# Two transformer layers on eight cores: combine weights spread by TensorE, products in PSUM, and a moved order

## The chip, the cores and the metric

The kernel runs on all 8 NeuronCores of one Trainium2 chip. Each core has TensorE (PE in the rows, with PEld for its weight loads), VectorE (DVE), ScalarE (ACT), GpSimd (POOL) and SyncE (SP), which issues the DMAs here. The metric is the device time in microseconds of the slowest core. The cores don't exchange data: every core computes layer 0 for all 2048 tokens, then attention and experts of layer 1 for its own share of the rows.

## What is computed

The input is x, 2048 tokens of 256 numbers in fp32. Cut to what matters:

```python
xn = layernorm(x)                                    # layer 0
qp, kp = elu(q) + 1, elu(k) + 1                      # 16 heads of 16
attn = (qp @ (kp.T @ v)) / (qp @ kp.sum() + 1e-6)    # linear attention
h = silu(xn @ w_gate) * (xn @ w_up)                  # 1024 wide
h = keep_the_2_largest_of_every_4(abs(h), h)
x = x + (attn @ o_w.T + o_b) + h @ w_down
xn = layernorm(x)                                    # layer 1
a = causal_softmax_attention(xn, heads=16, d=128)
scores = softmax(xn @ Wg.T)                          # 16 experts, the best 4 within 2 of 4 groups
combine = scores where chosen, else 0
h = silu(xn @ W1[e].T) * (xn @ W3[e].T)              # 176 wide per expert
y = sum_e combine[:, e] * (h @ W2[e].T) + shared expert (352 wide, weight 1)
x = x + a + y
```

Products are made with fp32 split in two parts (hi and lo, the names w0h and w0l, xTh and xTl, and so on): every matrix product is three matmuls over `PARTS` (hi·hi, hi·lo, lo·hi). So for every PSUM result that feeds another product, ACT copies the hi part out and DVE (or POOL) subtracts it for the lo part.

## The kernel before

There are two blocks of code, `layer0` (L115) and `attention_and_outputs` (L1091), with a meeting of all engines between them. In each, every engine has its list of calls, written out by hand, which it works off in order; semaphores tie the lists together. Nothing is scheduled by a planner: the order in the text is the order on the engine, and a wait holds all that stands behind it on that engine.

**Layer 0** takes the tokens in 4 chunks of 512 (`NCH`). First come, chunk by chunk, `turn` (transposition by PE), `queries`, `keys` and `key_token_sum`. `turn(n)` writes banks 6 and 7 of PSUM and `queries(n)` banks 4 and 5 for all n. So `queries(n)` waits at L313 until DVE has read the queries before (`query_features`, L861), which wait for ACT's exponential. POOL meanwhile splits weights (`weights_lo`), adds keys (`key_sums`) and adds the output's bias (`output_bias`). ACT's `key_exp(3)` waits for `key_sums(2)` (L595).

Then come the units of the feed-forward part: `gate_up(n, i)`, i from 0 to 7, each 12 matmuls into a pair of banks. Three pairs go round in the order of the list `uses` (L128 to L138), and `bank_free` (L346) makes each use wait until the use three places before it has been read: `member(n, i)` on DVE (L877) for a gate, `divide(n)` (L915) for a `spread`, `query_lo` (L942) for second queries, `turned_lo` (L937) for a second turn. `spread(n)` (L454, 4 matmuls over 32 rows) spreads the reciprocals of the denominators over the heads; it comes after unit 7 in chunk 0 and after unit 4 in the others. `spread(0)` also waits for `zr_lo` (DVE, L1022), the split of the reciprocals. `down(n, s)` (L381) needs the kept values' lo part (`kept_lo`, L910). After each group of four units DVE works through `compare`, `count`, `keep` and `kept_lo`. `project(n)` applies the attention's output weights, `second_turn` and `second_queries` prepare layer 1 once `second_sums` (L925), `second_scale` and ACT's `second_normed` (L633) are through, and `key_fold` multiplies the queries with the key weights. In the last chunk the list of PE ends: `project(3)`, folds 0, `down(3,1)`, folds 1 and 2, `second_turn(3)` (in `uses` too), `first_scores`, `second_queries(3)`, folds 3.

**Attention** goes in 17 steps i (`scores`, `turn`, `values`, `turn_out`), in which PE's matmuls follow each other closely. The router's `logits` (L1353, 12 small matmuls into bank 5) stand in step 0. They wait for `wg_lo` (DVE, L1763), this for `wg_hi` (ACT, L1549), and this for `b_in` at 64, which counts four small DMAs, among them `tie`. DVE chooses the experts in steps 1 to 8 (`CHOICE` = 1). At step 12 (`TABLE`) PE transposes the table of combine weights, ACT copies it to `cT` (L1555), and SP writes it to the tensor `ctab` in DRAM.

**Experts**: the rows of all experts' hidden layers and of the shared one make 25 units u of 128 rows; the first 22 hold routed experts only. PE's `up(u)` (L1413) is 12 matmuls of 256 columns into one bank (the half `0:OWN` for W1, the half `OWN:2*OWN` for W3) and `down(u)`, four units later, 6. Per unit: ACT `silu(u)` (L1536); DVE multiplies by the W3 half (L1812) into `h32` in SBUF, and then by the combine weights `cst` (L1817), which SP has brought from `ctab`, repeated over the partitions, in one or two DMAs per unit (L1275); ACT `hidden_hi` (L1542) and DVE `hidden_lo` (L1754) split the product, both reading `h32`. ACT (L1526) and POOL (L1625) split the unit's weights, four units ahead, from slots that SP fills with 384 KB each (L1268).

Of the kernel before, what the change touches and what calls it, by code (L numbers as in the profile page):

```python
# [5 lines left out]
F32 = mybir.dt.float32  # L6
# [64 lines left out]
def build(nc, d, ctab, out):  # L71

    with ExitStack() as top:
# [38 lines left out]
        attention_and_outputs(nc, d, m, ctab, out, sem, sbuf)  # L112


def layer0(nc, d, m, sem, sbuf, two_typed):  # L115
# [20 lines left out]
    uses += [("key", 0, 0), ("key", 0, 1), ("key", 1, 0), ("key", 1, 1), ("key", 2, 0), ("key", 2, 1), ("turn", L, 0), ("query", L, 0),  # L136
# [3 lines left out]
    def pair(kind, n, i=0):  # L140
        return (6, 4, 2)[place_of[kind, n, i] % 3]

    with ExitStack() as st:
# [72 lines left out]
        def tiles(n):  # L216
            return slice(n * TC, (n + 1) * TC)

# [23 lines left out]
        with nc.Block() as block:  # L242
# [58 lines left out]
            def _(pe):  # L301
                def turn(n):
                    if n:
                        pe.wait_ge(xl_rdy, n * KT)
                    for k in range(KT):
                        for j in range(TC):
                            pe.wait_ge(xn_rdy, n * TC + j + 1)
                            e = nc.tensor.transpose(ps[:, 6 + k, j * P:(j + 1) * P], xn[n][:, j, k * P:(k + 1) * P], ident[:])
                        e.then_inc(xT_ps, 1)

                def queries(n):
                    if n:
                        pe.wait_ge(qf_rdy, n * KT)  # L313
                    for h in range(KT):
                        i = 0
                        for k in range(KT):
                            pe.wait_ge(xh_rdy, n * KT + k + 1)
                            pe.wait_ge(xl_rdy, n * KT + k + 1)
                            for a, b in PARTS:
                                o = OFF_Q + k * D + h * P  # L320
                                e = nc.tensor.matmul(ps[:, 4 + h, :], w[a][:, o:o + P], x[b][:, k, cols(n)], start=i == 0, stop=i == 5)
# [24 lines left out]
                def bank_free(kind, n, i=0):  # L346

                    k = place_of[kind, n, i]
                    if k == 0:
                        pe.wait_ge(xl_rdy, NCH * KT)  # L350
# [115 lines left out]
                def second_turn(n):  # L466
                    bank_free("turn", n)
# [40 lines left out]
                turn(2)  # L508
                keys(1)
                key_token_sum(0)  # L510
                queries(2)
                turn(3)
                keys(2)
                key_token_sum(1)
                queries(3)
# [14 lines left out]
                gate_up(0, 7)  # L530
                spread(0)
                down(0, 0)
# [27 lines left out]
                second_queries(L)  # L560
# [4 lines left out]
            def _(act):  # L565
# [9 lines left out]
                def input_hi(n):  # L575
                    for k in range(KT):
                        act.wait_ge(xT_ps, n * KT + k + 1)
                        nc.scalar.activation(xTh[:, k, cols(n)], ps[:, 6 + k, :], ACT.Copy).then_inc(xh_rdy, 1)

                def query_parts(n):  # L580
                    if n == 0:
                        act.wait_ge(bq_rdy, 2)
                    for h in range(KT):
                        act.wait_ge(q_ps, n * KT + h + 1)
                        nc.scalar.activation(qp[:, h, cols(n)], ps[:, 4 + h, :], ACT.Relu, bias=nbq[:, h:h + 1], scale=-1.0).then_inc(rq_rdy, 1)
# [81 lines left out]
                root(2 * TC, 3 * TC, 2)  # L667
                query_exp(0)
                key_exp(0)
                weights_hi(2)  # L670
                root(3 * TC, NT, 3)
                query_parts(1)
                input_hi(2)
                query_exp(1)
                weights_hi(3)
                key_exp(1)
                weights_hi(4)
                query_parts(2)
# [44 lines left out]
                for n in range(1, NCH):  # L723
# [10 lines left out]
                    magnitude(n, 3)  # L734
                    kept_hi(n, 0)
# [6 lines left out]
                    divided_hi(n)  # L742
# [1158 lines left out]
```

## Time and profile before

| | us |
|---|---|
| median of 3 runs | 624.58 (623.63 to 639.08) |
| the profiled execution's own time | 624.79 |
| its span on the slowest core (core 1) | 622.8 |
| spans of the other cores | 612.4 to 621.0 |
| PE busy | 561.7 (90%) |
| DVE busy | 378.1 (61%) |
| ACT busy | 296.9 (48%) |
| POOL busy | 124.9 (20%) |
| layer 0 | 0 to 281.8 |
| attention | 281.8 to 520 |
| heads and output weights | 520 to 551 |
| experts and output | 551 to 622.8 |

The span runs from the first to the last instruction of a core; the time of the profiled execution is 2.0 us longer. In the rows below, x with a number is a count of instructions. A bracket at a row's end gives the idle time ahead of it and who ended it. The ends of matmuls are modelled, so distances between their starts are to be used. The PE clock is a share of full speed: 1.00 is 2.4 GHz, 0.50 is 1.2 GHz.

### The profile page before, as it was taken

The numbers are of one execution on the slowest core, as the hardware profiler recorded it, in microseconds if no ns is written. First come the engines' busy times: TensorE is split into PE (matmuls) and PEld (weight loads), VectorE is DVE, ScalarE is ACT, GpSimd is POOL, SyncE is SP. The second block draws the span as 40 slices with busy tenths as digits, with TensorE's granted clock in tenths as the row PEclk, the third lists the DMA queues.
The fourth block names the chain that finished last, engine by engine and source line by source line (L and its number), as shares of the span: only waits on it lengthen the run. The fifth ranks groups of instructions, "written<-read, shape, count | busy, mean of one in ns | idle before, by whom it ended". The sixth has DMA issues, their size and how long they took to land.

```text
span 622.8 us, 9586 instructions; the slowest of 8 cores (612.4 to 622.8 us)
## 1 busy us (share of the span) xinstructions
PE 561.7 (90%) x3686; PEld 505.0 (81%) x3686; DVE 378.1 (61%) x718; ACT 296.9 (48%) x555; POOL 124.9 (20%) x68
## 2 busy tenths in 40 slices
PE   4898986989989989774999999999999999998786
PEld 3787866868968959764999999999999989997786
DVE  5865297597688689554345555443445453448887
ACT  2776241444364376552345443544444434764543
POOL 0069500000000001118211000000000000687663
PEclk9899996999999999978899999999999999999999
DMA  8412000000010010205001000000001000547662
GB/s 182 164 51 68 6 0 1 0 6 1 0 39 2 0 39 1 72 1 124 1 7 62 1 2 1 1 1 1 1 2 36 1 0 2 161 155 203 151 195 69
DMA packets 14335, 28.18 MB, mean 45 GB/s; under 512 B 2497, under 2 KB 7506, under 8 KB 14290
## 3 DMA queue, kind: packets, MB, share of 16 engines
q1 hardware_dynamic: 14290, 27.58, 15.9%
q8 instruction: 29, 0.48, 0.3%
q14 instruction: 16, 0.13, 0.1%
HBM read 27.03 MB, written 0.28 MB: 44 GB/s over the span
## 4 chain that ended last, share of the span: by engine, by line
PE 41%; DMA 5%; DVE 4%; issue 2%; ACT 2%; SPq 0%; DVEq 0%; ACTq 0%
PE ps L1342 16%; PE ps L1312 15%; PE ps L1330 5%; DVE qp_f L1817 2%; DMA estg<-in_wexp 2%; DMA qp_f<-in_wexp 2%; PE ps L1387 2%; PE ps L1401 2%; DMA tie<-in_tie 1%; PE ps L1350 1%; DVE qp_f L1812 1%; ACT w0h L1526 0%; PE ps L1361 0%; ACT room_r L1542 0%; ACT qp_f L1536 0%
## 5 line engine op out<-in xcount | busy, mean ns | idle before, releaser
L1632 DVE TENSOR_REDUCE mx<-ps 128x1 f32<-128x1024 f32 (+7 forms) x48 | 42.5, 910 | 104.3 <-PE ps L1312 100.3
L1625 POOL TENSOR_TENSOR w0l<-estg,w0h 128x768 fp32r<-128x768 f32 (+1 forms) x19 | 40.0, 2120 | 237.7 <-ACT w0h L1526 237.7
L1342 PE MATMUL ps<-room_r,w0h 128*128 128x256 f32 x272 | 78.2, 288 | 0.0
L1342 PE MATMUL ps<-room_r,w0l 128*128 128x256 f32 x272 | 76.9, 283 | 0.0
L1342 PE MATMUL ps<-acc_r,w0h 128*128 128x256 f32 x272 | 76.9, 283 | 0.0
L1499 ACT ACTIVATE w0h<-ps 128x512 fp32r<-128x512 f32 x68 | 37.4, 597 | 65.2 <-PE ps L1330 65.0
L1492 ACT ACTIVATE qp_f<-ps,nb 128x1024 f32<-128x1024 f32 (+7 forms) x48 | 41.2, 865 | 41.7 <-DVE nb L1642 33.5
L377 PE MATMUL ps<-xTh,w0h 128*128 128x512 f32 x128 | 51.7, 404 | 9.1 <-DVE room_f L877 4.9
L1662 DVE TENSOR_TENSOR w0l<-ps,w0h 128x512 fp32r<-128x512 f32 x68 | 43.9, 685 | 16.1 <-ACT w0h L1499 16.0
L1312 PE MATMUL ps<-xTh,room_r 128*128 128x512 f32 (+2 forms) x160 | 50.9, 377 | 1.8 <-PEq L242 1.8
L1342 PEld LDWEIGHTS ps<-room_r,w0h 128*128 128x128 f32 x272 | 52.2, 192 | 0.0
L1342 PEld LDWEIGHTS ps<-acc_r,w0h 128*128 128x128 f32 x272 | 52.1, 192 | 0.0
L1342 PEld LDWEIGHTS ps<-room_r,w0l 128*128 128x128 f32 x272 | 52.0, 191 | 0.0
L377 PE MATMUL ps<-xTl,w0h 128*128 128x512 f32 x128 | 50.1, 391 | 0.0
L397 PE MATMUL ps<-w0h,room_r 128*128 128x256 f32 x256 | 49.2, 290 | 0.9 <-DVE room_r L910 0.9
L377 PE MATMUL ps<-xTh,w0l 128*128 128x512 f32 x128 | 49.9, 390 | 0.0
L397 PEld LDWEIGHTS ps<-w0h,room_r 128*128 128x128 f32 x256 | 41.7, 197 | 1.8 <-issue 1.7
L793 POOL TENSOR_TENSOR hh_r<-hh_f,hh_r 128x1024 fp32r<-128x1024 f32 x2 | 4.8, 2406 | 180.3 <-ACT hh_r L652 180.3
L1423 PE MATMUL ps<-xoh,w0h 128*128 128x256 f32 x100 | 29.2, 292 | 10.0 <-ACT w0h L1526 8.9
L377 PEld LDWEIGHTS ps<-xTh,w0h 128*128 128x128 f32 x128 | 24.1, 188 | 17.2 <-DVE room_f L877 6.2
L1330 PE MATMUL ps<-ident,qp_f 128*128 128x128 f32 x272 | 36.8, 279 | 0.7 <-DVE w0l L1662 0.6
L397 PE MATMUL ps<-w0l,room_r 128*128 128x256 f32 x128 | 36.9, 288 | 0.0
(268 smaller groups left out, 1527.5 us busy)
## 6 DMA issues: line engine op xcount, KB each, us to landing
qp_f<-in_wexp SPq DMA_DIRECT2D x13, 384.0 KB, 4.7
estg<-in_wexp SPq DMA_DIRECT2D x12, 384.0 KB, 4.8
room_f<-in_w SPq DMA_DIRECT2D x6, 512.0 KB, 4.1
estg<-in_wv SPq DMA_DIRECT2D x4, 512.0 KB, 9.7
estg<-in_wo SPq DMA_DIRECT2D x4, 512.0 KB, 4.3
acc_f<-in_x SPq DMA_DIRECT2D x3, 512.0 KB, 11.4
cst<-ctab SPq DMA_DIRECT2D x11, 128.0 KB, 3.4
room_f<-in_w SPq DMA_DIRECT2D x4, 256.0 KB, 6.4
```

Source lines behind the costliest of these rows:

```text
L377: e = nc.tensor.matmul(ps[:, pair("gate", n, i) + g, :], w[a][:, o:o + P], x[b][:, k, cols(n)], start=c == 0, stop=c == 5)
L397: e = nc.tensor.matmul(ps[:, t // 2, (t % 2) * D:(t % 2 + 1) * D], hs[a][:, j, t * P:(t + 1) * P], w[b][:, o:o + D], start=s == 0 and t % ...
L1312: e = nc.tensor.matmul(flat(a, a + w), place(qk[x], j, g)[:, k, :], xT[y][:, k, tok:tok + w], start=n == 0, stop=n == 5 and not ends, skip ...
L1330: e = nc.tensor.transpose(ps[:, turned(c), k * P:(k + 1) * P], pr[i % 2][:, t * P:(t + 1) * P], ident[:])
L1342: e = nc.tensor.matmul(ps[:, 6 + u % 2, 0:D], pt[a][:, t, :], xn[b][:, t - at, :], start=t == at and k == 0, stop=t == at + j and k == 2)
L1387: e = nc.tensor.matmul(ps[:, head_bank(h), 0:OWN], wv[a][h][:, k * HD:(k + 1) * HD], oT[b][h // 8][:, k, :, h % 8 * R:(h % 8 + 1) * R], st ...
L1423: e = nc.tensor.matmul(ps[:, bank(u), z * OWN:(z + 1) * OWN], ring[a][u % RING][:, c + k * P:c + (k + 1) * P], xo[b][:, k, :], start=i == ...
L1492: nc.scalar.activation(pr[i % 2][:, a:b], flat(a, b), ACT.Exp, bias=nb[:, i % 2, k:k + 1], scale=SCALE, accum_out=rs[:, i, x:x + 1]).then_ ...
L1499: nc.scalar.activation(pth[:, c * TC:(c + 1) * TC, :], ps[:, turned(c), :].rearrange("p (t x) -> p t x", x=P), ACT.Copy).then_inc(pt_hi, 1)
L1625: nc.gpsimd.tensor_tensor(b, staged(k), a.bitcast(F32), ALU.subtract).then_inc(w_lo, 1)
L1632: nc.vector.tensor_reduce(mx[:, i % 2, x:x + 1], flat(a, b), AX.X, ALU.max).then_inc(mx_rdy, 1)
L1662: nc.vector.tensor_tensor(ptl[:, c * TC:(c + 1) * TC, :], ps[:, turned(c), :].rearrange("p (t x) -> p t x", x=P), pth[:, c * TC:(c + 1) * ...
```

## The change

1. **Experts.** The table of combine weights stays in the core. PE's transposition puts experts 0 to 7 in rows 0 to 7 and 8 to 15 in rows 32 to 39; ACT takes its hi part `cTh`, DVE its lo part `cTl` (at step 12, ahead of DVE's `lo(12, 0)`; PE's `turn(12, 1)` now waits for it). A new input `sel` (64 rows by 1408, loaded during attention, copied by ACT at step 11) says which expert a hidden row belongs to. `spread_weights(u)` multiplies 8 rows of `sel` with `cTh` and `cTl`, 2 matmuls of 256 columns, into the half of the bank that `silu(u)` has read. They are issued in the middle of `up(u + 1)`. DVE multiplies silu's result first with that half and then with the W3 half, and leaves the product in PSUM; `hidden_hi` and `hidden_lo` read it there. ACT has `hidden_hi(u - 1)` ahead of `silu(u)`. The tensor `ctab` and the DMAs of `cst` are gone.
2. **Spreads of layer 0.** `spread(0)` comes after `down(0, 0)`; `spread(n)` comes after unit 1 of its chunk. `divide(n)` moves forward with it on DVE, `divided_hi(n)` on ACT. In chunk 0 `divide(0)` comes after `count(1)`.
3. **Queries' banks.** The first turn and the queries of a chunk share one pair, 6 and 7 for even chunks, 4 and 5 for odd ones. `queries(n)` no longer waits for the queries before; `turn(n)`, from n = 2, waits for those of n - 2. The first phase's calls on ACT, DVE and POOL are reordered: both roots stand ahead of the first exponential, `output_bias(0)` and `(1)` come first on POOL, ACT's `weights_hi(7)` comes behind `key_exp(3)`.
4. **Tail of layer 0.** `second_turn(3)` uses banks 0 and 1, comes ahead of fold (2, 1) and waits for the last sums; `second_queries(3)` comes ahead of `first_scores`. DVE does `second_scale(3)` ahead of `key_lo(4)`; ACT's table load for the exponential comes behind `key_weights_hi(3)`.
5. **Logits.** `wg` has a semaphore of its own. The logits stand in step 1, the choice starts in step 2.

```diff
@@ spreads and banks
-            if i == (4 if n else 7):
+            if i == (1 if n else 7):
                 uses.append(("spread", n, 0))
+        def input_pair(n):
+            return 4 if n % 2 else 6
-                    if n:
-                        pe.wait_ge(xl_rdy, n * KT)
+                    if n >= 2:
+                        pe.wait_ge(qf_rdy, (n - 1) * KT)
                 def queries(n):
-                    if n:
-                        pe.wait_ge(qf_rdy, n * KT)
@@ PE's list in layer 0
-                spread(0)
                 down(0, 0)
+                spread(0)
                 for n in range(1, NCH):
                     gate_up(n, 0)
                     gate_up(n, 1)
+                    spread(n)
                     gate_up(n, 2)
...
-                    gate_up(n, 4)
-                    spread(n)
-                    for i in range(5, NI0):
+                    for i in range(4, NI0):
...
                 key_fold(2, 0)
+                pe.wait_ge(o_add, NCH)
+                second_turn(L)
                 key_fold(2, 1)
-                second_turn(L)
-                pe.wait_ge(o_add, NCH)
+                second_queries(L)
                 pe.wait_ge(qk_lo, NH // 2)
                 pe.wait_ge(m["c_bf"], 2)
                 first_scores(nc, m)
-                second_queries(L)
@@ logits
-                    if i == 0:
+                    if i == 1:
                         logits()
-                        act.wait_ge(b_in, 64)
-                        nc.scalar.activation(wgh[:], wg[:], ACT.Copy).then_inc(wg_hi, 1)
+                        act.wait_ge(wg_in, 16)
+                        nc.scalar.activation(wgh[:], wg, ACT.Copy).then_inc(wg_hi, 1)
@@ experts on PE
+                def spread_weights(u):
+                    if u == 0:
+                        pe.wait_ge(sel_rdy, 1)
+                        pe.wait_ge(cT_lo, 1)
+                    pe.wait_ge(sg_rdy, u + 1)
+                    r, c = u // SELU * ZB, u % SELU * P
+                    for i, table in enumerate((cTh, cTl)):
+                        e = nc.tensor.matmul(ps[:, bank(u), 0:OWN], sel[r:r + EG, c:c + P], table[r:r + EG, :], start=i == 0, stop=i == 1,
+                                             skip_group_check=True)
+                    e.then_inc(c_ps, 1)
...
-                        pe.wait_ge(h_rdy, u - HBANKS + 1)
+                        pe.wait_ge(h_lo, u - HBANKS + 1)
                     for z, c in enumerate((W1, W3)):
+                        if z and 0 < u <= ROUTED:
+                            spread_weights(u - 1)
@@ experts on ACT
-                    act.wait_ge(hc_rdy, u + 1)
+                    act.wait_ge(h_rdy, u + 1)
...
-                    nc.scalar.activation(hh[:, u % HSLOTS, :], h32[:, u % 3, :], ACT.Copy).then_inc(h_hi, 1)
+                    nc.scalar.activation(hh[:, u % HSLOTS, :], ps[:, bank(u), OWN:2 * OWN], ACT.Copy).then_inc(h_hi, 1)
@@ experts on DVE
-                    nc.vector.tensor_tensor(h, sg[:, u % 2, :], ps[:, bank(u), OWN:2 * OWN], ALU.mult).then_inc(h_rdy, 1)
+                    if u < ROUTED:
+                        dve.wait_ge(c_ps, u + 1)
+                        nc.vector.tensor_tensor(a, a, ps[:, bank(u), 0:OWN], ALU.mult).then_inc(sgc_rdy, 1)
+                        dve.wait_ge(sgc_rdy, u + 1)
+                    nc.vector.tensor_tensor(h, a, h, ALU.mult).then_inc(h_rdy, 1)
                     if u:
                         hidden_lo(u - 1)
-                    dve.wait_ge(h_rdy, u + 1)
-                    dve.wait_ge(cw_in[u % CSLOTS], 16 * combine_loads(u))
-                    nc.vector.tensor_tensor(h, h, cst[:, u % CSLOTS, :], ALU.mult).then_inc(hc_rdy, 1)
```

Where the order moves: **PE, middle of one `up(u)` in the experts' loop**. Before:

```order
L1423 MATMUL ps<-xol,w0h 128x256
L1423 MATMUL ps<-xoh,w0l 128x256
L1423 MATMUL ps<-xoh,w0h 128x256
L1423 MATMUL ps<-xol,w0h 128x256
L1423 MATMUL ps<-xoh,w0l 128x256
L1423 MATMUL ps<-xoh,w0h 128x256
L1423 MATMUL ps<-xol,w0h 128x256
L1423 MATMUL ps<-xoh,w0l 128x256
```

and now, with the 2 new matmuls of the unit before between the six of W1 and the six of W3:

```order
L1427 MATMUL ps<-xoh,w0h 128x256
L1427 MATMUL ps<-xol,w0h 128x256
L1427 MATMUL ps<-xoh,w0l 128x256
L1412 MATMUL ps<-cTh,sel_r 128x256
L1412 MATMUL ps<-cTl,sel_r 128x256
L1427 MATMUL ps<-xoh,w0h 128x256
L1427 MATMUL ps<-xol,w0h 128x256
L1427 MATMUL ps<-xoh,w0l 128x256
L1427 MATMUL ps<-xoh,w0h 128x256
```

Nothing else moves there; the 2 matmuls are added in 22 of the 25 units.

**DVE, the same loop.** Before, two units: silu's result by the W3 half (L1812), the split of the unit before (L1754), the combine weights from SBUF (L1817):

```order
L1754 TENSOR_TENSOR room_r<-qp_f,room_r 128x256
L1817 TENSOR_TENSOR qp_f<-qp_f,cst 128x256
L1812 TENSOR_TENSOR qp_f<-qp_f,ps 128x256
L1754 TENSOR_TENSOR room_r<-qp_f,room_r 128x256
L1817 TENSOR_TENSOR qp_f<-qp_f,cst 128x256
L1812 TENSOR_TENSOR qp_f<-qp_f,ps 128x256
```

Now, two units: both products stand ahead of the split, and all three read one operand in PSUM:

```order
L1821 TENSOR_TENSOR qp_f<-qp_f,ps 128x256
L1823 TENSOR_TENSOR ps<-qp_f,ps 128x256
L1761 TENSOR_TENSOR room_r<-ps,room_r 128x256
L1821 TENSOR_TENSOR qp_f<-qp_f,ps 128x256
L1823 TENSOR_TENSOR ps<-qp_f,ps 128x256
L1761 TENSOR_TENSOR room_r<-ps,room_r 128x256
```

**PE, end of chunk 0 in layer 0.** Before, L377 is the last unit, L463 `spread(0)`, L397 `down(0, 0)`:

```order
L377 MATMUL ps<-xTl,w0h 128x512
L377 MATMUL ps<-xTh,w0l 128x512
L463 MATMUL ps<-w0h,hdb 128x512
L463 MATMUL ps<-w0l,hdb 128x512
L463 MATMUL ps<-w0h,hdb 128x512
L463 MATMUL ps<-w0l,hdb 128x512
L397 MATMUL ps<-w0h,room_r 128x256
L397 MATMUL ps<-w0l,room_r 128x256
L397 MATMUL ps<-w0h,room_r 128x256 x2
```

Now `down(0, 0)` (L401) ends, `spread(0)` (L467) follows, then the first unit of chunk 1 (L381):

```order
L401 MATMUL ps<-w0l,room_r 128x256
L401 MATMUL ps<-w0h,room_r 128x256
L467 MATMUL ps<-w0h,hdb 128x512
L467 MATMUL ps<-w0l,hdb 128x512
L467 MATMUL ps<-w0h,hdb 128x512
L467 MATMUL ps<-w0l,hdb 128x512
L381 MATMUL ps<-xTh,w0h 128x512
L381 MATMUL ps<-xTl,w0h 128x512
L381 MATMUL ps<-xTh,w0l 128x512
```

The spread and the down have changed places.

## Rows read from the trace of the kernel before

**Rows 1.** waits of PE: us in total, times, longest us

```profile
PE ps L1423 <- ACT w0h L1526: 8.9, 7, 2.1
...
PE ps L463 <- DVE w0l L1022: 7.9, 1, 7.9
PE ps L1361 <- DVE wgl L1763: 6.1, 1, 6.1
PE ps L377 <- DVE room_f L877: 4.9, 3, 1.7
PE ps L377 <- DVE qp_f L915: 4.2, 3, 1.4
PE ps L471 <- DVE w0l L947: 4.0, 1, 4.0
PE ps L321 <- DVE qp_f L861: 2.9, 1, 2.9
PE ps L342 <- DVE room_f L865: 2.2, 1, 2.2
```

**Rows 2.** stretches: us; busy PE, PEld, DVE, ACT, POOL; PEclk, DMA share, GB/s

```profile
98.60:104.00 5.40, 5.36 (x20) 4.54 (x21) 5.40 (x7) 0.77 (x1) 0.00 (x0) 0.50 0.00 0
294.50:302.00 7.50, 7.50 (x30) 6.81 (x31) 3.12 (x9) 1.20 (x2) 4.63 (x5) 0.50 0.03 11
310.00:520.00 210.00, 209.64 (x1486) 192.24 (x1484) 98.32 (x224) 95.74 (x212) 4.79 (x2) 1.00 0.03 9
551.00:620.00 69.00, 58.00 (x455) 55.32 (x454) 57.57 (x76) 34.65 (x74) 43.90 (x24) 1.00 0.55 148
```

**Rows 3.** span of another core and mean granted clock

```profile
core 2: 612.4 us, clock 0.983
```

**Rows 4.** waits of all engines: the one ahead of the last keys

```profile
ACT room_f L597 <- POOL ksum_f L784: 3.7, 1, 3.7
```

**Rows 5.** timeline of DVE (start us, us, line, op) ahead of the first spread

```profile
89.53 2.49 DVE L910 TENSOR_TENSOR room_r<-hh_f,room_r 128x512 fp32r<-128x512 f32 x4
```

**Rows 6.** timeline of DVE in chunk 1: members 3 and 4

```profile
122.00 0.69 DVE L877 TENSOR_TENSOR hh_f<-sg_f,ps 128x512 f32<-128x512 f32 x1 [3.10 <-PE ps L377]
...
135.36 0.69 DVE L877 TENSOR_TENSOR room_f<-sg_f,ps 128x512 f32<-128x512 f32 x1
```

**Rows 7.** timeline of ACT in chunk 1: second normalisation of four tiles

```profile
138.77 2.08 ACT L633 ACTIVATE acc_f<-acc_f,nb,rstd 128x256 f32<-128x256 f32 x4 [1.27 <-DVE nb L932]
```

**Rows 8.** timeline of DVE in the last chunk: kept_lo ahead of down(3,1)

```profile
246.62 2.50 DVE L910 TENSOR_TENSOR room_r<-room_f,room_r 128x512 fp32r<-128x512 f32 x4
```

**Rows 9.** timeline of PE around spread(1), between full-height matmuls

```profile
130.00 0.39 PE L377 MATMUL ps<-xTh,w0l 128*128 128x512 f32 x1
130.32 0.49 PE L463 MATMUL ps<-w0h,hdb 32*128 32x512 f32 x1
...
131.77 0.40 PE L377 MATMUL ps<-xTl,w0h 128*128 128x512 f32 x1
132.00 0.39 PE L377 MATMUL ps<-xTh,w0l 128*128 128x512 f32 x1
```

**Rows 10.** chain that ended last, attention begins: start us, us, what

```profile
284.18 8.42 DMA tie<-in_tie
...
294.48 2.70 PE ps L1361 x12
...
304.14 5.81 PE ps L1342 x48
```

**Rows 11.** timeline of DVE in the experts' loop

```profile
572.26 0.42 DVE L1812 TENSOR_TENSOR qp_f<-qp_f,ps 128x256 f32<-128x256 f32 x1 [1.12 <-ACT qp_f L1536]
572.60 1.52 DVE L1754 TENSOR_TENSOR room_r<-qp_f,room_r 128x256 fp32r<-128x256 f32 x1
574.05 2.08 DVE L1817 TENSOR_TENSOR qp_f<-qp_f,cst 128x256 f32<-128x256 f32 x1
```

**Rows 12.** timeline of POOL in the same stretch

```profile
572.03 3.81 POOL L1625 TENSOR_TENSOR w0l<-estg,w0h 128x768 fp32r<-128x768 f32 x2 [2.42 <-ACT w0h L1526]
```

More of the change, by code:

```diff
@@ L68, with build @@
 PARTS = ((0, 0), (0, 1), (1, 0))
-def build(nc, d, ctab, out):
+def build(nc, d, out):
     with ExitStack() as top:
@@ L140, in pair @@
     def pair(kind, n, i=0):
+        if kind == "turn" and n == L:
+            return 0
         return (6, 4, 2)[place_of[kind, n, i] % 3]
@@ L507, in _ @@
                 queries(1)
[L508 to L515, printed above, removed]
+                for n in range(1, L):
+                    keys(n)
+                    turn(n + 1)
+                    key_token_sum(n - 1)
+                    queries(n + 1)
                 keys(3)
@@ L1023, in _ @@
                 compare(1)
+                count(1)
                 divide(0)
-                count(1)
                 divided_lo(0)
@@ L1036, in _ @@
                     kept_lo(g)
+                    divide(n)
                     member(n, 2)
@@ L1046, in _ @@
                     member(n, 5)
-                    divide(n)
+                    divided_lo(n)
                     member(n, 6)
-                    divided_lo(n)
                     member(n, 7)
@@ L1063, in _ @@
                 second_sums(L)
-                key_lo(4)
-                key_lo(5)
                 second_scale(L)
-                for h in range(6, 12):
+                for h in range(4, 8):
                     key_lo(h)
                 turned_lo(L)
+                for h in range(8, 12):
+                    key_lo(h)
                 query_lo(L)
@@ L1154, in attention_and_outputs @@
         estg = sbuf(st, "estg", [P, STAGED, WC], F32)
-        cT32 = sbuf(st, "cT32", [P, MT, P], F32)
-        cT = sbuf(st, "cT", [P, OWN], F32)
-        cst = sbuf(st, "cst", [P, CSLOTS, OWN], F32)
+        with nc.sbuf_tensor("cT32", [P, MT, P], F32, side="left") as cT32:
+            pass
+        cTl = sbuf(st, "cTl", [P, MT, P], FR)[:].rearrange("p t x -> p (t x)")
+        cTh = sbuf(st, "cTh", [P, OWN], FR)
+        with nc.sbuf_tensor("sel_f", [P, SELU * P], F32, side="left") as sel_f:
+            pass
+        sel = sbuf(st, "sel_r", [P, SELU * P], FR)
+        bo1, wg = sel_f[:, 4 * OWN:4 * OWN + D], sel_f[:, 5 * OWN:5 * OWN + KT * E].rearrange("p (k e) -> p k e", k=KT)
         bv = sbuf(st, "bv", [P, NH], F32)
-        bo1 = sbuf(st, "bo1", [P, D], F32)
-        wg = sbuf(st, "wg", [P, KT, E], F32)
         wgh = sbuf(st, "wgh", [P, KT, E], FR)
         wgl = sbuf(st, "wgl", [P, KT, E], FR)
-        cb = sbuf(st, "cb", [P, MT, E + 1], F32)
+        cb = sbuf(st, "cb", [P, MT, E], F32)
         tie = sbuf(st, "tie", [P, E, E], F32)
@@ L1868 @@
     i = np.arange(P)
+    sel = np.zeros((2 * ZB, 8 * INTER1), np.float32)
+    for k in range(2):
+        sel[k * ZB + np.arange(8 * INTER1) // INTER1, np.arange(8 * INTER1)] = 1.0
     shared = {
-        "w0": w0, "bq0": g["L0_attn_q_b"].reshape(KT, P).T,
+        "sel": sel, "w0": w0, "bq0": g["L0_attn_q_b"].reshape(KT, P).T,
         "bkv0": np.concatenate([g["L0_attn_k_b"], g["L0_attn_v_b"]]), "bo0": g["L0_attn_o_b"],
@@ L1895 @@
     out = nc.dram_tensor("out", (OWN // P, P, D), F32, kind="ExternalOutput").ap()
-    ctab = nc.dram_tensor("ctab", (E + 1, OWN), F32, kind="Internal").ap()
-    build(nc, aps, ctab, out)
+    build(nc, aps, out)
     r = run_bass_kernel_spmd(nc, maps, core_ids=list(range(CORES)))
```

147 lines of the change are left out of this document (72 added, 75 removed).

## The prediction

> **What bounds the kernel now.** I read the waits of PE first, then the stretches, then the timelines at each wait. In attention PE is busy for 209.64 of 210 us at full clock [rows 2], so nothing there can be gained. The other stages lose time in single waits of PE: 7.9 us ahead of `spread(0)` (L463), 6.1 us ahead of the logits (L1361), 4.9 + 4.2 us in three chunks (L377), 4.0 us ahead of the second turn of the last chunk (L471), 2.9 and 2.2 us in the first phase (L321, L342), and 8.9 us in the experts' loop (L1423) [rows 1]. Behind a long wait the clock of PE stood at 0.50 (1.2 GHz): for 5.4 us behind `spread(0)`, for 7.5 us behind the logits [rows 2]. So a long wait costs its length and about half of such a stretch.
>
> The experts take 69.0 us, 25 units at 2.76 us. PE has 18 matmuls of 256 columns per unit. Where PE is packed, 48 of them take 5.81 us [rows 10], 0.121 each. The 450 take 54.5 us, so about 14 us of the stage are waits, a few matmuls of the own order and the end. The cause stands in the loop's timelines: while POOL splits weights from 572.03 for 3.81 us [rows 12], DVE's L1812, which reads one operand in PSUM, takes 0.42 us, but L1754 and L1817, with both inputs in SBUF, take 1.52 and 2.08 us [rows 11]. That holds up `hidden_hi`, this the copies of weights on ACT, and these PE.
>
> The profiled execution took 624.79 us, with a span of 622.8; the median is 624.58, so both are one level, and I add and subtract on 624.8. All times below that begin "now" are worked out in the old clock of the profile.
>
> **Experts: +0.3 us.** DVE's three operations now read PSUM, so each should take 0.42 us whatever POOL does; L1812's row is the nearest [rows 11]. `hidden_hi` and `silu` are under 0.45 us each, weights on ACT under 0.9, POOL 1.9 per unit [rows 12]. The loop from spread to spread is product, product, `hidden_hi`, `silu` with their hand-overs: 4 × 0.42 plus some 0.4, about 2.1 us. PE's own work is more than that, so PE sets the pace. Its 2 new matmuls cost 0.24 us by length. But they use 8 rows of the array, and the nearest operation shows what going into and out of a part of the rows costs: from the start at 130.00 to the start at 132.00 there are 7 intervals with the four 32-row matmuls of `spread(1)` inside [rows 9]. They take 2.00 us. Seven at the undisturbed 0.23 (131.77 to 132.00) are 1.61. So a visit costs 0.39 us beyond its matmuls. A spread unit then takes 2.18 + 0.24 + 0.39 = 2.81 us. The sum: 450 × 0.121 = 54.5, 22 visits at 0.63 = 13.9, own order and first waits about 0.9, against 69.0 now: 69.3. The bounds of the visit are 0.24 (nothing for the change of rows) and 0.63; I take 0.63, since it is read from the same kind of matmul. By 0.24 the stage would take 60.7 and the gain be 8.3 us.
>
> A rule of the Trainium skill would make the visit cheap. In "TensorE: Matmul & The Clock Gate", part 3 on packing small matmuls, weight loads into another row group are pulled ahead of matmuls still in flight. By it the visit would cost about its 0.24 us. The same skill, "TensorEngine Tiling (Array Packing)", key properties, says that changing the tiling mode drains the engine, which would speak against the change. The trace sides with the second: its 0.39 us are an interval that nothing was waited for.
>
> What hides nothing here: `cst`'s DMAs vanish, 128 KB a unit beside 384 KB of weights, but with DMA at a share of 0.55 [rows 2] they weren't the limit.
>
> **Logits: -9.0 us.** The chain holds the load of `tie` (284.18, 8.42 us), then the logits at 294.48 and the first `values` at 304.14 [rows 10]. Now ACT copies `wg` as soon as it has landed, and the logits wait for nothing in step 1. PE's work between is two turns (0.9), 6 scores of 512 columns (1.4), two turns, 6 scores. From 288.25, with some 0.5 us for DVE's maxima and `lo(0, 0)`, which now set the turns, `values` begins at 293.5: 10.6 earlier. That is the wait of 6.1, 2.7 us of logits, and the rest the half clock. The logits come back in step 1 at full clock, 1.3 us, and DVE's copy of them may hold PE for 0.3. Bounds: 6.1 - 0.3 (the clock doesn't recover) and 10.6.
>
> **`spread(0)` and chunk 1: -6.8 us.** `kept_lo(0)` ends at 92.0 [rows 5]; PE is free at 90.7, so `down(0, 0)` runs from 92.1 to 97.9 instead of behind the spread. The spread follows at 98.5, the first unit at 99.6 (before: 107.9). Some of the 8.3 us goes again. `spread(1)` in its new place waits for `divide(0)`, which now stands behind `compare(1)` and `count(1)`: until 106.2. Unit 2 waits for `member(1, 0)`, behind `divided_lo(0)`: until 109.3. Unit 3 ends at 118.15 instead of 121.9: -3.7. Then the chunk's own waits: member 4 ends 14.1 us after unit 3's end (122.00 to 136.05) [rows 6]. Before, only 12.9 us of PE's work lay between, and unit 6 waited 1.7, unit 7 for `divide` 1.4. Now unit 6 waits for member 3, only unit 7 for member 4, with 14.7 us of work ahead. Late next is the second turn: ACT's last normalised tile comes 4.8 us after member 4 (140.85) [rows 7], PE is there after 3.6, and the turn ends 1.0 us later than its work asks. So a chunk gains 3.1 - 1.0 = 2.0, and chunk 1 another 1.1, as its spread has already run: -3.1.
>
> **Chunks 2 and 3: -3.9 us**, 1.95 each by the same working.
>
> **Tail of layer 0: -1.1 us.** `kept_lo(7)` ends at 249.1 [rows 8], and DVE's list from member 4 to it is as long as before. PE, now 10.7 us early, waits for it: `down(3, 1)` begins 7.8 us early, behind a wait of 3.3 us instead of 0.9 (-2.9 of the gain). A wait of that length lowers the clock: 1.8 us by the half of a stretch of 3.5 us. Behind it, from the end of `down(3, 1)` to folds 3 it was 21.9 us; now it is 16.0: sums and statistics 4.0, own rows landed 4.9, normalisation 7.0, turn 7.6, its split 9.8, second queries 12.7, `first_scores` 15.5, queries' split 16.0. The wait of 4.0 us (L471) [rows 1] and its slow clock shrink to waits of 2.3 and 1.0. The balance is 5.8 - 2.9 - 1.8.
>
> **First phase: -1.1 us.** The wait of 2.9 us (L321) [rows 1] and its slow stretch go, since the queries have their own banks. But the last key sum waits for `key_exp(3)`, and this for POOL's `key_sums(2)` (3.7 us on ACT [rows 4]), whose chain is no shorter. It gains only that `weights_hi(7)` moved behind it, so that POOL doesn't hold DVE's `key_features(3)`. Bounds: 0 and 2.9 + 2.2.
>
> **Table: +1.1 us.** At step 12 `turn(12, 1)` now waits for DVE's `cTl` (0.45 us), which stands behind 1.3 us of maxima. ACT's copy of `sel` at step 11, 1.5 us by its length, lies in 2.7 us of idle time ahead of the first `hi`.
>
> **Sum.** -1.1 - 6.8 - 3.9 - 1.1 - 9.0 + 1.1 + 0.3 = -20.5: 604.3 us. Core 2 is at 612.4 [rows 3]; it waited less for the logits and gains less, so the cores come closer, and the slowest isn't another one.
>
> **The rivals.**
> - *The visits cost only their matmuls:* 0.24 instead of 0.63, 596 us. For it: nothing but that 256 columns aren't 512. Against: [rows 9]. The page on TensorE gives this case. 0.15.
> - *Layer 0 gives its gains back:* new waits of 2 to 3 us (last keys, `spread(1)`, `down(3, 1)`, turn 3) lower the clock each time, as behind those of [rows 2]: three more stretches of about 5 us at half clock, +7 us, 611 us. 0.15.
> - *The experts' loop is bound by hand-overs:* each of the five steps needs 0.2 us more than I count, 3.15 us a unit, +8.5, 613 us. For it: PE, ACT and DVE now pass the unit in a circle within one unit's time. 0.07.
> - *Slower than before:* PE waits for `silu` in the middle of `up`, and `silu` stands behind the copy of weights on ACT. If that copy waits for its DMA in most units, all that is behind it in PE's list is held as well. At 4.5 us a unit that gives 648 us. It decides from 4.1 us on (20.8 us of other gains and 12.5 for 2% over 25 units, on 2.76). Against: DMA has 0.45 of its time free [rows 2] and loses a quarter of its bytes. 0.03.
>
> **How the numbers follow.** The forecast, 604.3, has 0.60; its own range is 598 to 610, from the logits' bound (+3.2), the first phase (+1.1, -4.0) and 2 to 3 us in layer 0. The whole range, 594 to 613, takes in 596, 611 and half of 613. Two per cent, about what a measurement of this kernel can tell from no change, is 612.1: faster 0.60 + 0.15 + 0.09 + 0.03 = 0.87, slower 0.02, the same 0.11.
>
> **What would show it.** Experts: starts around L1412 with 0.6 us more per unit than 18 × 0.121, DVE's three operations at 0.42, PE without waits on L1526, the stage 68 to 71 us. Logits: no wait over 1 us between 282 and the first `values`, 11.5 us after attention's begin. `spread(0)`: waits of 1.4, 0.5, 0.7 and 2.0 us in place of 7.9. Tail: a wait of about 3 us ahead of `down(3, 1)`. Wrong it would be above all if a visit costs far less or more than 0.63 us: 0.1 us of it is 2.2 us of the time.

## The result, and the profile after

The changed kernel took 620.14 us (median of 4 runs, 618.80 to 640.65) against 624.77 us before: a ratio of 0.9925, interval 0.9897 to 0.9953. So it is 0.75% faster, under the 2% below which the forecast counts it as the same. The forecast was 604.3, with a range of 594 to 613. In every one of these four runs at least one pair of cores ran at a granted clock that the other cores didn't have, while three of the four of the kernel before had none (by their times: in all later runs with such a pair it took 634 us or more).

Spans and clocks of all cores of the changed kernel:

```profile
core 0: 613.4 us, clock 0.978
core 1: 605.0 us, clock 0.992
core 2: 610.4 us, clock 0.980
core 3: 608.0 us, clock 0.983
core 4: 618.4 us, clock 0.937
core 5: 617.3 us, clock 0.941
core 6: 607.1 us, clock 0.986
core 7: 610.1 us, clock 0.986
```

Core 1, on whose rows the forecast stands, went from 622.8 to 605.0, and with 2.0 us around the span that is 607. But core 0 takes 8.4 us more, and the pair 4 and 5 another 5.0. The stretches of core 4 and then of core 1 (columns as in [rows 2]):

```profile
82.00:242.00 160.00, 158.70 (x803) 136.58 (x803) 124.99 (x217) 73.31 (x122) 0.00 (x0) 0.81 0.03 9
310.00:500.00 190.00, 188.90 (x1350) 173.90 (x1349) 89.10 (x208) 87.18 (x192) 4.81 (x2) 1.00 0.03 8
```

```profile
82.00:242.00 160.00, 151.83 (x865) 129.46 (x863) 133.74 (x235) 76.73 (x127) 2.42 (x1) 0.99 0.03 9
```

Core 4 is held at 0.81, neither of the two levels of [rows 2], for 160 us, and then gets the full clock back although attention is denser. Starts of its 128x512 matmuls lie 0.263 us apart instead of 0.227.

The waits of PE on core 1 answer to [rows 1]:

```profile
PE ps L346 <- DVE room_f L868: 4.8, 2, 2.4
PE ps L401 <- DVE room_r L913: 4.6, 2, 3.1
PE ps L476 <- ACT acc_f L634: 3.9, 12, 1.4
...
PE ps L381 <- DVE hh_f L880: 1.8, 1, 1.8
PE ps L337 <- DVE room_f L857: 1.4, 1, 1.4
```

The waits of 7.9, 6.1, 4.0 us and all those of the experts are gone. A wait of 3.1 us stands ahead of `down(3, 1)`, as forecast. Not forecast is the first phase: `key_token_sum` (L346) waits twice for the keys' features, 2.4 us each time, where it waited once for 2.2 us before (L342 in [rows 1]). The stages, in us, worked out from the starts of PE's blocks in the timelines of all cores with the full grant, that is without a stretch at 0.81 (8 before, 6 after; a core's mean clock is then above 0.965):

| stretch, to the start of | forecast | core 1 | mean of full-grant cores |
|---|---|---|---|
| `values` of layer 0 (70.9 to 72.2; mean 69.5 to 75.8) | -1.1 | +1.3 | **+6.2** |
| second queries of chunk 0 | -6.8 | -5.5 | -5.7 |
| `down(3, 1)` (chunks 2, 3 and the new wait) | -1.0 | -0.6 | -0.7 |
| first scores of attention | -4.0 | -4.6 | -4.2 |
| first `values` of attention | -10.6 | -10.6 | -7.8 |
| experts (logits in step 1, table) | +2.7 | +2.2 | +2.3 |
| the end | +0.3 | -0.1 | +1.0 |
| sum | -20.5 | -17.8 | -8.8 |

The experts' loop, PE's timeline around a visit on core 1:

```profile
562.08 0.28 PE L1427 MATMUL ps<-xol,w0h 128*128 128x256 f32 x1
562.20 0.28 PE L1427 MATMUL ps<-xoh,w0l 128*128 128x256 f32 x1
562.41 0.38 PE L1412 MATMUL ps<-cTh,sel_r 8*128 8x256 f32 x1
562.63 0.27 PE L1412 MATMUL ps<-cTl,sel_r 8*128 8x256 f32 x1
562.84 0.39 PE L1427 MATMUL ps<-xoh,w0h 128*128 128x256 f32 x1
563.06 0.28 PE L1427 MATMUL ps<-xol,w0h 128*128 128x256 f32 x1
```

From 562.20 to 563.06 there are 0.86 us with 4 intervals, of which two of 0.12 belong to the neighbours: a visit costs 0.62 us, forecast 0.63. A unit takes 2.77, forecast 2.81. DVE's operations there (L1821, L1823 and L1761, which answer to [rows 11]), while POOL works:

```profile
568.05 0.42 DVE L1821 TENSOR_TENSOR qp_f<-qp_f,ps 128x256 f32<-128x256 f32 x1 [1.56 <-PE ps L1412]
568.51 0.43 DVE L1823 TENSOR_TENSOR ps<-qp_f,ps 128x256 f32<-128x256 f32 x1
568.85 0.42 DVE L1761 TENSOR_TENSOR room_r<-ps,room_r 128x256 fp32r<-128x256 f32 x1
```

### The profile page after: what moved, and what is told of

It is laid out like the page before. It is cut to its first block, busy times and chain, and to the rows that moved or that the text cites. A ratio compares the mean times of both kernels' runs of the same rounds, so it can differ in the third digit from the quotient of the medians.

```text
span 618.4 us, 9605 instructions; the slowest of 8 cores (605.0 to 618.4 us)
## 1 busy us (share of the span) xinstructions
PE 587.9 (95%) x3730; PEld 527.4 (85%) x3730; DVE 347.3 (56%) x716; ACT 296.7 (48%) x554; POOL 123.0 (20%) x67
## 4 chain that ended last, share of the span: by engine, by line
PE 49%; POOL 1%; DVE 1%; DMA 1%; ACT 1%; issue 1%; DVEq 0%; ACTq 0%; SPq 0%; POOLq 0%
PE ps L1332 16%; PE ps L1302 15%; PE ps L1427 6%; PE ps L1320 5%; PE ps L1437 3%; PE ps L1412 2%; POOL w0l L1631 1%; PE ps L1340 1%; DMA estg<-in_wo 1%; PE ps L1378 1%; PE ps L1392 1%; DVE mx L1638 0%; PE ps L1306 0%; ACT w0h L1530 0%; DVE w0l L1668 0%
## 5 line engine op out<-in xcount | busy, mean ns | idle before, releaser
L381 PE MATMUL ps<-xTh,w0h 128*128 128x512 f32 x128 | 56.9, 444 | 1.1 <-DVE hh_f L880 1.1
L401 PE MATMUL ps<-w0h,room_r 128*128 128x256 f32 x256 | 53.4, 307 | 2.6 <-DVE room_r L913 2.6
L381 PE MATMUL ps<-xTl,w0h 128*128 128x512 f32 x128 | 55.8, 436 | 0.0
L381 PE MATMUL ps<-xTh,w0l 128*128 128x512 f32 x128 | 55.8, 436 | 0.0
L401 PEld LDWEIGHTS ps<-w0h,room_r 128*128 128x128 f32 x256 | 46.1, 220 | 3.3 <-issue 3.2
L401 PE MATMUL ps<-w0l,room_r 128*128 128x256 f32 x128 | 39.1, 305 | 0.0
L1320 PEld LDWEIGHTS ps<-ident,qp_f 128*128 128x128 f32 x272 | 31.2, 140 | 6.1 <-issue 3.1
L381 PEld LDWEIGHTS ps<-xTh,w0h 128*128 128x128 f32 x128 | 28.1, 219 | 8.0 <-DVE hh_f L880 1.6
```

What stands on the lines that cost most here:

```text
L381: e = nc.tensor.matmul(ps[:, pair("gate", n, i) + g, :], w[a][:, o:o + P], x[b][:, k, cols(n)], start=c == 0, stop=c == 5)
L401: e = nc.tensor.matmul(ps[:, t // 2, (t % 2) * D:(t % 2 + 1) * D], hs[a][:, j, t * P:(t + 1) * P], w[b][:, o:o + D], start=s == 0 and t % ...
L1320: e = nc.tensor.transpose(ps[:, turned(c), k * P:(k + 1) * P], pr[i % 2][:, t * P:(t + 1) * P], ident[:])
```

## The experiments

Two questions stood open: what lost 7 us in the first phase, and what brings the 0.81. Ten experiments were run, one of them the changed kernel again. Two neighbouring cores with a stretch at 0.81 are called a held pair below. I compare cores with the full grant with each other, and beside them the cores with one stretch at 0.81 (mean clock 0.925 to 0.96). Mean spans over all runs, cores in brackets:

| kernel | full grant | one stretch of 0.81 | pairs held, of all | its runs, us |
|---|---|---|---|---|
| before (same chip) | 618.8 (148) | 632.4 (57) | 38 of 112 | 622.2 to 674.4 |
| `l0_old` | 614.1 (18) | 628.2 (14) | 7 of 16 | 620.6 to 635.5 |
| `l0_new` | 612.4 (58) | 620.8 (22) | 11 of 40 | 617.7 to 627.4 |
| `spreads_old` | 613.1 (62) | 627.5 (14) | 9 of 40 | 618.2 to 648.8 |
| `after_again` | 608.5 (42) | 618.8 (8) | 11 of 32 | 616.1 to 666.4 |
| `first_old` | 604.0 (20) | 615.3 (8) | 6 of 16 | 609.3 to 653.5 |
| `hi_early` | 604.8 (22) | 615.6 (10) | 5 of 16 | 618.0 to 622.8 |
| `bias_late` | 603.6 (2) | 612.7 (30) | 15 of 16 | 616.5 to 619.4 |
| `both_moved` | 603.2 (2) | 611.1 (46) | 23 of 24 | 614.7 to 619.0 |
| `full_rows` | 593.4 (2) | 602.8 (46) | 23 of 24 | 606.8 to 608.5 |
| `wait_back` | 606.2 (28) | 617.7 (36) | 18 of 32 | 617.1 to 623.6 |

The last two ran on another chip, where the kernel before had 618.5 (48) and 631.1 (28), and 20 of 44 pairs held.

### The halves and the parts

**`l0_old`** joins the function `layer0` of before with the new `attention_and_outputs`; **`l0_new`** is the other way round.

> Layer 0 of the kernel before, attention and experts of the changed one. In the changed kernel's profile cores 4 and 5 run at a granted clock of 0.81 from 82 to 242 us, the other six don't, and every timed run had one such pair of cores (mean clock 0.936 to 0.941). Theory A (the first phase sets it off: its new waits of 2.4 and 1.4 us ahead of 82 us): no pair here; time = 624.8 - 9.0 (logits) + 1.1 (table) + 0.3 (experts) = 617.2. Theory B (layer 0 without its long waits is too dense, whichever edit took them out): no pair here either, 617.2. Theory C (the pair has nothing to do with layer 0's order; the changed experts or chance bring it): a pair at 0.94 again, 625 or more.

> Layer 0 of the changed kernel, attention and experts of the kernel before. Theories A and B: the pair at 0.81 is there (mean clock of two cores near 0.94), so that pair's attention begins about where it did before, and the time is 622 to 628. Theory C: no pair; the time is 624.8 - 12.9 (the sum of layer 0's terms) = 611.9.

Layer 0 alone is worth -6.4 us, attention and experts alone -4.7 (both 618.8 less the full-grant mean); both together -10.3. The prediction's terms give -12.9 and -7.6, so both halves fell short of it. Pairs were held in both, and in the kernel before, so theories A and B fall as to where the 0.81 comes from: it needs none of the changed parts. In `l0_new` it began at 36 us, in the changed kernel at 82.

**`first_old`**: the first phase of before, everything else new.

```diff
-                        pe.wait_ge(qf_rdy, (n - 1) * KT)
+                        pe.wait_ge(xl_rdy, n * KT)
...
-                e = nc.tensor.matmul(ps[:, input_pair(n) + h, :], ...
+                e = nc.tensor.matmul(ps[:, 4 + h, :], ...
```

> The changed kernel with the first phase as before (banks 4 and 5 for all queries, the old lists of PE, ACT, DVE and POOL up to the first unit). Theory A: no pair at 0.81, time 604.3 + 1.1 = 605.4, up to 608. Theory B: the pair stays, 619 to 621. Theory C: the pair comes with the experts, 619 to 621.

Its full-grant cores take 604.0 against 608.5: the change of the first phase, forecast at -1.1, costs 4.5 us. One run without a held pair took 609.26, the others 617.8 to 653.5 with held pairs.

**`spreads_old`**:

```diff
-                down(0, 0)
                 spread(0)
+                down(0, 0)
...
-                    spread(n)
                     gate_up(n, 2)
...
                     gate_up(n, 4)
+                    spread(n)
```

On DVE and ACT, `divide` and `divided_hi` move back with them.

> The changed kernel with spread(0) ahead of down(0, 0) and spread(n) behind unit 4, as before; so the wait of 7.9 us ahead of the first spread is back. Theory A: the pair at 0.81 is there, since it begins at 82 us, ahead of that wait: its slow clock hides part of the waits, 622 to 630. Theory B: the wait breaks the dense stretch, no pair, 604.3 + 10.7 = 615. Theory C: the pair is there, 622 to 630.

Four of ten runs had no held pair (618.2 to 620.3), the others had, so the wait of 7.9 us doesn't keep it off either. The moved spreads are worth 613.1 - 608.5 = 4.6 us, not the 10.7 of forecast: part is lost behind the new waits of chunk 1, and 1.5 us in the tail. Core 0 of the changed kernel in chunk 1:

```profile
112.00:122.00 10.00, 7.63 (x23) 5.44 (x22) 7.63 (x13) 5.76 (x10) 0.00 (x0) 0.73 0.00 0
```

The tail of `spreads_old` takes 26.8 us from `down(3, 1)` to the scores, 1.5 less than in the changed kernel.

### The first phase

In the changed kernel's core 0, DVE's second norm (L845) and POOL's additions of the bias (L792), which now stand first on POOL:

```profile
22.86 5.38 DVE L845 TENSOR_SCALAR room_f<-acc_f,mv,rstd 128x256 f32<-128x256 f32 x4
```

```profile
21.70 4.80 POOL L792 TENSOR_TENSOR acc_f<-acc_f,bo 128x1024 f32<-128x1024 f32 x2 [21.25 <-DMA resid<-in_heads]
...
62.33 1.79 POOL L782 TENSOR_TENSOR w0l<-room_f,w0h 128x512 fp32r<-128x512 f32 x1 [2.83 <-ACT w0h L570]
...
68.76 2.36 POOL L787 TENSOR_TENSOR ksum_f<-ksum_f,room_f 128x1024 f32<-128x1024 f32 x1
```

Two things are to be seen. The four norms take 5.38 us beside POOL's 4.80 (5.4 to 5.5 on cores 0, 3 and 6; on the other five, core 1 among them, they start later beside the same additions and take 2.1). And POOL later waits 2.83 us for the copy `weights_hi(7)`, which ACT now does behind the last exponential, so that the key sums start at 68.76 and PE waits for them. Four kernels followed.

> The changed kernel once more, beside the kernel before on one chip. So far every one of its four runs had a pair of cores with 0.81 for 160 us; on the chip of the last four kernels 14 of 18 runs of the kernel before had one too. Theory D (which pair is held at 0.81, and whether, has nothing to do with the kernel): runs without such a pair occur in both kernels; the changed one then takes 613.4 (its slowest core at full grant) + 2.0 = 615.4, give or take 1.5, the one before 622 to 625. Theory E (the changed order provokes it): no run of the changed kernel is without a pair at 0.94 or less, while some of the kernel before are.

**`bias_late`** puts POOL's list back:

```diff
-                output_bias(0)
-                output_bias(1)
                 weights_lo(2)
...
                 weights_lo(5)
-                output_bias(2)
+                output_bias(0)
```

> The changed kernel with POOL's list as before: the additions of the output's bias stand behind the splits of weights again, not at the front. Theory F (two bias additions on POOL, 4.8 us from 21.7, slow DVE's second norm of four tiles from 1.4 to 5.4 us, and that delays the first phase): the norm takes 1.4 us; on cores with the full clock the last values of layer 0's first part start 2 to 4 us earlier than the 75.8 us of the changed kernel, and the core's span is 606 instead of 609. Theory G (the splits of weights, late on ACT behind the exponentials, delay POOL's last key sums and so PE): the norm is fast again, but PE still waits for the key sums and drops to half clock; the values at 75, the span 608.

**`hi_early`** puts three copies on ACT back:

```diff
+                weights_hi(4)
                 query_parts(2)
...
+                weights_hi(6)
                 query_parts(3)
                 query_exp(3)
-                weights_hi(6)
-                key_exp(3)
                 weights_hi(7)
+                key_exp(3)
```

> The changed kernel with ACT's weight copies 4, 6 and 7 ahead of the query steps and of the last key exponential, as before. Theory G: POOL's last key sums come by 4 us or more earlier, PE's wait of 1.6 us for them and the half clock behind it go; the values at 71 to 72, the span 605. Theory F: the norm still takes 5.4 us; the values at 74 to 75, the span 608.

**`both_moved`** is both at once.

> Both at once: the new banks and turns of the first phase with the old places of POOL's bias additions and ACT's weight copies. If F and G hold together, the whole loss of the first phase goes: values at 68.5 to 70 on cores with the full clock (70.0 with the whole first phase as before), span 602 to 604. A run without a pair at 0.81 takes 606 to 608, and this is the fastest version. If the shared banks themselves cost something, the values stay at 71 or later.

`after_again`: two of eight runs had no held pair, 616.13 and 616.84, against 622.2 to 625.3 for the five of the kernel before without one. So E falls, and this is the change's worth at full grant: 616.5 against 623.7, 7.2 us or 1.2%.

`bias_late`, core 6, DVE's norm with POOL elsewhere:

```profile
22.01 1.38 DVE L845 TENSOR_SCALAR room_f<-acc_f,mv,rstd 128x256 f32<-128x256 f32 x4
```

F holds as to the norm: 1.38 instead of 5.38 us. (No core of this profile had the full grant at the `values`, so these can't be compared.) Moved alone, the additions also bring POOL's last key sums forward, to 63.08 on this core, and leave PE a wait of 0.5 us for them:

```profile
63.08 2.39 POOL L787 TENSOR_TENSOR ksum_f<-ksum_f,room_f 128x1024 f32<-128x1024 f32 x1
```

The Trainium skill, "SBUF — State Buffer", section "SBUF: two separate sides", has this rule: when an operation of DVE uses both of its ports, or has two inputs in SBUF, it shares a pair of ports with GpSimd, and the pair goes whole to whoever comes first. The 5.38 us beside POOL's 4.80 agree with it; which mode the norm ran in, no run here shows.

`hi_early`, core 0: the key sums on POOL, and PE and clock at 66 to 80 us beside those of the changed kernel's core 0:

```profile
61.59 2.36 POOL L787 TENSOR_TENSOR ksum_f<-ksum_f,room_f 128x1024 f32<-128x1024 f32 x1
```

```profile
66.00:80.00 14.00, 14.00 (x93) 11.16 (x93) 5.18 (x10) 5.20 (x9) 1.54 (x2) 1.00 0.01 2
```

```profile
66.00:80.00 14.00, 12.36 (x53) 10.29 (x52) 2.98 (x7) 3.75 (x7) 8.66 (x5) 0.76 0.02 5
```

The middle fence is `hi_early`, the last the changed kernel. G holds too: layer 0's `values` start at 70.6 (mean of the full-grant cores) instead of 75.8, and the spans fall to 604.8, though the norm on this core still takes 4.25 us. The wait for the sums was only 1.6 us; behind it the clock is at half for some 6 us. Which move costs more isn't shown: either one taken back alone brings the key sums early enough, and the spans at full grant are 603.6 for `bias_late` (two cores only) and 604.8 for `hi_early`, against 603.2 for both at once, so the two costs don't add up. In `both_moved` the two cores with the full grant start their `values` at 67.2, earlier than the 69.5 of before: the new first phase does gain, once its two costs are gone. Of this only 0.8 us reach the end of the span (603.2 against the 604.0 of `first_old`, on two cores).

### The held pairs

In `both_moved` 23 of 24 pairs were held at 0.81, in the profiled run from 32 us on, and in `bias_late` 15 of 16, against a third in the kernel before. In both PE's longest wait from 12 to 32 us is 1.3 us. **`wait_back`** adds a single wait to `both_moved`:

```diff
                 def queries(n):
+                    if n == 1:
+                        pe.wait_ge(qf_rdy, KT)
```

> The version with both lists moved back, with one wait put back on PE: the queries of chunk 1 wait for DVE's features of chunk 0, as in the kernel before. In that version 22 of 24 pairs of cores ran at 0.81 from 32 to 192 us, in the versions with a wait of 2 to 4 us of PE ahead of 30 us only 1 or 2 pairs of four per run, from 62 us on or later. Theory L (PE without a wait from 8 to 32 us brings the 0.81, a wait ahead of it keeps it off): a wait of about 3 us at 22.5 and half clock to 28, and 0 to 2 pairs a run at 0.94; cores with the full grant end at 603 to 605, those with 0.81 at 615 to 618. Theory M (something else in that version brings it): still 3 or 4 pairs a run at 0.94 from 32 us.

Core 0 of `both_moved`, then core 0 of `wait_back`, at 22 to 30 and 34 to 66 us:

```profile
22.00:30.00 8.00, 6.45 (x43) 5.47 (x42) 7.12 (x16) 7.91 (x11) 2.52 (x1) 1.00 0.01 3
34.00:66.00 32.00, 32.00 (x154) 28.14 (x152) 13.19 (x17) 19.85 (x26) 28.77 (x12) 0.81 0.17 58
```

```profile
22.00:30.00 8.00, 4.07 (x11) 3.24 (x12) 6.23 (x15) 5.46 (x6) 2.54 (x1) 0.57 0.01 4
34.00:66.00 32.00, 30.45 (x166) 26.75 (x164) 15.20 (x19) 22.63 (x28) 27.49 (x12) 1.00 0.19 58
```

The wait came out at 5.8 us, not 3:

```profile
25.93 0.80 PE L327 MATMUL ps<-xTh,w0h 128*128 128x512 f32 x1 [5.76 <-DVE qp_f L866]
```

With it, 18 of 32 pairs were held instead of 23 of 24, more than L expected; in the profiled run one pair, from 68 us on and not from 32. `full_rows` below, whose first phase is that of `both_moved`, had 23 of 24 pairs held on the same chip as `wait_back`, so it isn't the chip. L holds as to the begin at 32 us in the profiled run, and only in part as to the number. But the kernel got slower, 621.68 against 615.28: held cores take 617.7 us here, and 611.1 in `both_moved`, where the stretch begins earlier. The two were run on different chips, so this last comparison leans on the kernel before, whose cores are alike on both (618.8 and 618.5).

### The visit's 0.38 us

**`full_rows`** is `both_moved` with a spread over all 128 rows. Of the array's rows all but 8 multiply by zero.

```diff
-                        e = nc.tensor.transpose(ps[:, CT, t * P:(t + 1) * P], cT32[:, t, :], ident[:])
+                    for g in range(2): ...
+                            e = nc.tensor.transpose(ps[:, CT, g * OWN + t * P:g * OWN + (t + 1) * P], cT32[:, t, g * ZB:g * ZB + P], ident[:])
...
-                        e = nc.tensor.matmul(ps[:, bank(u), 0:OWN], sel[r:r + EG, c:c + P], table[r:r + EG, :], ...
+                        e = nc.tensor.matmul(ps[:, bank(u), 0:OWN], sel[:, c:c + P], table[:, g:g + OWN], ...
```

> The version with both lists moved back, and the spread of the combine weights over all 128 rows of the array instead of 8: the table of weights stands twice, once with experts 0 to 7 in rows 0 to 7, once with experts 8 to 15 there, all other rows zero, and the selection matrix has 128 rows. 2 matmuls of 256 columns as before. Theory H (the 0.38 us by which a visit goes beyond its two matmuls is the change between 128 and 8 rows): starts around the spread lie 0.12 apart, a unit takes 2.40 instead of 2.77 us, the stage 63.7 instead of 71.8, the whole 8 us less than the version it is built on: 607. Theory I (it is the price of the other operand, or of entering another bank half, whatever the rows): a unit stays at 2.77, the time at 615. Theory K (PE gets faster, but the circle of silu, two products and hidden_hi then sets the pace): 2.5 to 2.7 us a unit with waits of PE ahead of the spread.

PE around the same place on core 4:

```profile
561.71 0.28 PE L1429 MATMUL ps<-xoh,w0l 128*128 128x256 f32 x1
561.83 0.28 PE L1414 MATMUL ps<-cTh,sel_r 128*128 128x256 f32 x1
561.95 0.28 PE L1414 MATMUL ps<-cTl,sel_r 128*128 128x256 f32 x1
562.06 0.28 PE L1429 MATMUL ps<-xoh,w0h 128*128 128x256 f32 x1
```

All starts lie 0.12 apart: a visit costs 0.24 us, a unit 2.39, and the stage 64.4 us instead of 71.8. H holds; only the stage is 0.7 us longer than it said. The Trainium skill's rule in "TensorEngine Tiling (Array Packing)", key properties, that a change of the tiling mode drains the engine, agrees with the 0.38 us. The Trainium skill's rule that the prediction sets against it ("TensorE: Matmul & The Clock Gate", part 3, weight loads into another row group) doesn't bear on the visit: the matmuls around it cover all 128 rows, the 8 of the visit among them. The whole takes 607.47 us (606.84 to 608.52, 6 runs), 7.8 less than `both_moved` on the other chip. It is the fastest version, faster than both kernels in every run: 2.4% below the best time of the kernel before on any chip (622.18), and 2.0% below the changed one's median of 620.14, or 1.5% below its 616.5 without a held pair.

## Why the prediction was wrong

**Held up.** The experts: 2.77 us a unit for 2.81, DVE at 0.42 to 0.43 for all three operations, no wait of PE; the stage 71.8 us on core 1 for the 71.9 of before (its end included). The visit at 0.62 for 0.63, from one row of layer 0 [rows 9]. The logits on core 1: 10.6 for 10.6 ahead of the first `values`. The wait of 3.1 us ahead of `down(3, 1)` for 3.3, and the tail behind it 4.2 to 4.6 us shorter for 4.0. On core 1 the sum is 2.7 us off, 2.4 of which are the first phase. That it comes so near is in part luck: core 1 is the earliest of all eight cores behind the first phase (72.2 us; the others 74.4 to 79.0) and, with core 3, had the longest wait for the logits.

**First phase, "-1.1 us": the step that failed**, with size and sign. I wrote that it "gains only that `weights_hi(7)` moved behind it, so that POOL doesn't hold DVE's `key_features(3)`". The same move makes POOL late: it waits 2.83 us for that copy, the key sums come at 68.76, and on five of eight cores PE waits 1.6 us for them with some 6 us of half clock behind. And I costed the two bias additions at the front of POOL at nothing, though [rows 11, 12] show what POOL's work does to DVE in the experts' loop; here it made 5.4 us out of 1.38 on three cores and 2.1 on five. Measured: +6.2 in the stage, 4.5 in the span.

**"The slowest isn't another one": failed.** The forecast rests on core 1, which waited 6.1 us for the logits where core 2 waited less. The mean of the cores gains 7.8 there, not 10.6. And core 1 is the only one with no half clock ahead of 60 us (core 0 has 0.66 as its mean from 28 to 38 us). So the slowest core at full grant is core 0, 8.4 us later; 6.8 of them stand already at the `values` of layer 0 (79.0 against 72.2).

**The spreads, "-6.8" and "-3.9":** the right mechanism; to the second queries of chunk 0 it measured -5.5. Alone, by `spreads_old`, 4.6 us of the span for 10.7.

**The rival that layer 0 gives its gains back** by half clock (611) comes nearest to what the full-grant cores did, and only in part. It had 0.15, and I gave it 7 us. The runs of `after_again` without a held pair took 616.1 and 616.8, some 12 us more than forecast; in the table 7.3 of them are lost in the first phase, 1.1 at the spreads and 2.8 ahead of attention's first `values`. The last isn't layer 0's doing: several other cores had waited less for the logits before (2.5 us on cores 2 and 6 against 6.1 on core 1).

**The clock of 0.81 was in no rival.** In [rows 1 to 3] there is no trace of it, since no core of the profiled run of before had it. The Trainium skill has a page that speaks of it, "TensorE: Matmul & The Clock Gate", section "Seeing it yourself": a peak-current limiter that takes a whole die to 13/16 of the clock (1.95 GHz) for as long as the load lasts. The level agrees with 0.81. The rest doesn't: here single pairs of cores were held, in the profiled run for 160 us, and let go ahead of attention, in which PE is busy 188.9 of 190 us. That isn't so in every run either: in the profile of `after_again` cores 6 and 7 were held from 36 to 503 us, but for half clock behind waits, and cores 4 and 5 from 290 us to the end. This is core 4 in attention:

```profile
310.00:500.00 190.00, 189.03 (x1175) 174.00 (x1175) 79.93 (x184) 77.02 (x168) 4.04 (x2) 0.81 0.03 8
```

Whether the 0.81 comes from that limiter, no run here shows. It added 5.0 us in the profiled run (618.4 less 613.4).

## What to carry to other kernels

When work is moved on a helper engine, follow both what it now runs beside and what it now waits for: two small moves, bias additions to the front of POOL and weight copies behind exponentials on ACT, cost more than the stall they came with. A short matmul over a few rows between full ones can cost far more than its columns (0.62 us for 0.24 here); where zeros can fill the array, try it. On eight cores, sum over each core and look for the slowest, and count the granted clock of every core before a difference of 1% is given to the code.

## What the runs showed of the hardware

- **A third granted clock, 0.81,** on pairs of cores (0 and 1, 2 and 3, and so on), in most profiles for one stretch of some 160 us (82 to 242, 36 to 196, 62 to 222, 68 to 224), in that of `after_again` for far longer. It occurred in every kernel. In the kernel before, a core with one such stretch takes 13.6 us more, in the changed one 10, and 8 where the stretch begins at 32 us.
- **A beginning without waits of PE over 1.3 us from 12 to 32 us brought it on nearly all pairs,** 15 of 16, 23 of 24 and 23 of 24 in three kernels, and a wait of 5.8 us, put back ahead of 26 us, moved it later in the profiled run and made it rarer (18 of 32). Why a single pair is held in one run and another in the next stayed open.
- **Changing between 128 and 8 rows costs 0.38 us for the way in and out,** with nothing waited for; with zeros in the other 120 rows it costs nothing.
- **A norm of four 128x256 tiles from SBUF to SBUF on DVE takes 1.38 us alone, and beside POOL's additions 5.38 us or 2.1 us,** by where in them it starts.
